# Transformer block with adaptive layer norm and routed experts on one core: another order of the first loads, the first layer norm and the gate rows

**Profile.** How to read it: one execution, slowest core, us unless ns; L and a number is a source line. 1 busy time by engine, 2 the same in 40 slices (tenths; PEclk the granted TensorE clock), 3 DMA queues, 4 the chain that set the end, 5 groups by cost and what they waited for, 6 DMA issues and landing times.

```text
span 273.2 us, 5275 instructions
## 1 busy us (share of the span) xinstructions
PE 247.1 (90%) x1540; PEld 193.8 (71%) x1540; DVE 192.9 (71%) x674; ACT 111.5 (41%) x315; POOL 125.3 (46%) x147
## 2 busy tenths in 40 slices
PE   1689999999999999999999879998999999999940
PEld 1425586869779688797788867545999998776730
DVE  2633679899999999998888895662666655755540
ACT  2025545454372464534727142104444444455520
POOL 1331436341323735825444176350466655775570
PEclk9997999999999999999999997999999999999995
DMA  6999999999000110101139033237888899410000
GB/s 158 300 341 349 321 323 348 345 290 294 3 2 1 60 59 29 61 29 59 60 114 310 2 117 136 99 115 251 254 259 276 264 365 315 132 34 9 10 9 4
DMA packets 32535, 44.44 MB, mean 163 GB/s; under 512 B 4140, under 2 KB 27704, under 8 KB 32248
## 3 DMA queue, kind: packets, MB, share of 16 engines
q1 hardware_dynamic: 28920, 35.65, 42.9%
q0 software_dynamic: 3584, 8.42, 8.6%
HBM read 29.14 MB, written 19.11 MB: 177 GB/s over the span
## 4 chain that ended last, share of the span: by engine, by line
PE 60%; DMA 11%; issue 9%; DVE 9%; POOL 6%; ACT 2%; SPq 0%; POOLq 0%; DVEq 0%
PE bank L651 12%; PE bank L740 8%; DMA out<-tok 7%; PE bank L694 7%; PE bank L672 6%; PE bank L752 5%; POOL out L589 4%; PE bank L681 3%; PE bank L875 3%; PE bank L870 2%; PE bank L899 2%; PE bank L712 2%; PE bank L658 2%; PE bank L616 2%; DMA w_gu<-in_L_wmod 1%
## 5 line engine op out<-in xcount | busy, mean ns | idle before, releaser
L589 POOL DMA_INDIRECT out<-tok x48 | 47.4, 987 | 35.9 <-issue 18.5
L543 POOL TENSOR_TENSOR arena<-arena 128x512 f32<-128x512 f32 x16 | 20.3, 1268 | 45.9 <-issue 36.4
L556 POOL DMA_INDIRECT sorted_rows<-tok,pos_all x32 | 32.0, 1001 | 13.9 <-issue 7.3
L651 PE MATMUL bank<-arena,w_qk 128*128 128x512 f32 x64 | 35.6, 666 | 1.1 <-ACT arena L944 0.9
L740 PE MATMUL bank<-ht,w_sgu 128*128 128x256 f32 x128 | 33.3, 386 | 1.6 <-DVE sh_act_t L1249 0.9
L1381 DVE TENSOR_TENSOR tok<-tok,bank 128x256 f32<-128x256 f32 x48 | 20.1, 420 | 20.0 <-ACT tok L1071 14.6
L870 PE MATMUL bank<-tok,w_gu 128*128 128x128 f32 x256 | 33.9, 275 | 0.0
L899 PEld LDWEIGHTS bank<-arena,tok 128*128 128x128 f32 x192 | 26.4, 191 | 10.0 <-issue 9.0
L870 PEld LDWEIGHTS bank<-tok,w_gu 128*128 128x128 f32 x256 | 31.1, 192 | 0.2 <-issue 0.2
L899 PE MATMUL bank<-arena,tok 128*128 128x128 f32 (+1 forms) x192 | 29.5, 276 | 1.6 <-ACT tok L1076 1.1
L1071 ACT ACTIVATE tok<-bank 128x256 f32<-128x256 f32 x48 | 18.5, 385 | 26.5 <-PE bank L870 17.0
(11 more groups left out here) (137 smaller groups left out, 462.3 us busy)
## 6 DMA issues: line engine op xcount, KB each, us to landing
tok<-sorted_rows SPq DMA_DIRECT2D x48, 192.5 KB, 4.1
sorted_rows<-w_gu SPq DMA_DIRECT2D x1, 6352.5 KB, 24.2
w_gu<-in_L_ffn_routed_gate_w SPq DMA_DIRECT2D x4, 1024.0 KB, 13.1
w_gu<-in_L_ffn_routed_up_w SPq DMA_DIRECT2D x4, 1024.0 KB, 12.1
sorted_rows<-sorted_rows SPq DMA_DIRECT2D x16, 192.5 KB
tok<-in_L_attn_x SPq DMA_DIRECT2D x8, 256.0 KB, 5.3
out<-tok POOLq DMA_INDIRECT x48
tab<-in_table SPq DMA_DIRECT2D x1, 528.5 KB, 4.7
```

What stands on the lines that cost most here:

```text
L543: nc.gpsimd.tensor_tensor(qkt[:, b.k % 2, m], rope_parts[:, 2 * m], rope_parts[:, 2 * m + 1], ALU.add).then_inc(rot_done, 1)
L556: nc.gpsimd.indirect_dma_start(out=sorted_rows, out_offset=bass.IndirectOffsetOnAxis(ap=pos_all[:, b.k, j:j + 1], axis=0), in_=tok[:, b.k, ...
L589: nc.gpsimd.indirect_dma_start(out=out_rows, out_offset=bass.IndirectOffsetOnAxis(ap=rows_in[:, o.k % RING, C_NUM:C_NUM + 1].bitcast(I32), ...
L651: nc.tensor.matmul(to[:, :], w_qk[:, n], ht[:, b.k % 2], start=True, stop=True).then_inc(full, 1)
```

**Old kernel.**

- time, median of 3: 275.99 us (275.37 to 276.71)
- profiled execution, time / span: 274.98 us / 273.2 us
- TensorE busy: 247.1 us, 90% of the span
- VectorE busy: 192.9 us, 71%
- GpSimd busy: 125.3 us, 46%
- ScalarE busy: 111.5 us, 41%
- chain that ended last, by engine: TensorE 60%, DMA 11%, issue 9%, VectorE 9%, GpSimd 6%, ScalarE 2%

**Reference program.**

```python
mod = (_silu(c) @ wmod).reshape(8, 6, 1, -1)
sa, ca, ga, sb, cb, gb = (mod[:, i] for i in range(6))
ga = (2 * (ga >= 0) - 1) * jnp.maximum(jnp.abs(ga), 0.25)
gb = (2 * (gb >= 0) - 1) * jnp.maximum(jnp.abs(gb), 0.25)
h = _layernorm(x) * (1 + ca) + sa
x = x + ga * attention(h, w_q, w_k, w_v)     # rope on q and k, causal softmax over 512 tokens
h = _layernorm(x) * (1 + cb) + sb
x = x + gb * ffn(h, ...)                     # shared SwiGLU + top-1 of 32 routed experts
```

**Modification.** SyncE loads batch 0 of x ahead of the condition's weights, those come in two halves, and ScalarE's queue issues the loads of the projection weights. Each batch of x has a semaphore of its own. VectorE makes the projection weights, the first shift and scale and the first normalised batch ahead of the gates; GpSimd makes the first rstd ahead of its three casts. The gate rows of pair 0 stand behind two projections of batch 0, those of pair 1 at the end of step 0, and those of pairs 2 and 3 in step 1; they use the bank of the router instead of the two banks of the scores.

```diff
--- before.py
+++ after.py
@@ -277,9 +277,10 @@
         s_angles = sem("s_angles")
         s_router = sem("s_router")
         s_cond = sem("s_cond")
+        s_wmod = [sem("s_wmod_first"), sem("s_wmod_rest")]
         s_sel = sem("s_sel")
         s_weights = sem("s_weights")
-        s_x = [sem("s_x_first"), sem("s_x_rest")]
+        s_x = [sem(f"s_x{b}") for b in range(NB)]
         s_shared_w = sem("s_shared_w")
         s_routed_w = sem("s_routed_w")
         s_down_w = [sem(f"s_down_w{n}") for n in range(E // 8)]
@@ -408,19 +409,20 @@
         @block.sync
         def _(sp):
             sp.dma_start(c_cols[:, :], c.rearrange("b d -> d b"), allow_slow_non_contiguous=True).then_inc(s_cond, 16)
-            sp.dma_start(wmod_sb[:, :], wmod).then_inc(s_cond, 16)
-            sp.dma_start(tok[:, 0, :, C_BASE:C_BASE + D], x_tok[:, 0]).then_inc(s_x[0], 16)
-
-            for n, w in enumerate((w_q, w_k, w_v)):
-                sp.dma_start(w_rep[:, n],
-                             w.rearrange("q d h -> q (d h)").unsqueeze(1).broadcast_to([HEAD_D, HEADS, D])
-                             ).then_inc(s_weights, 16)
+
+            def load_x(b):
+                sp.dma_start(tok[:, b, :, C_BASE:C_BASE + D], x_tok[:, b]).then_inc(s_x[b], 16)
+
+            load_x(0)
+            sp.dma_start(wmod_sb[:, 0:3 * D], wmod[:, 0:3 * D]).then_inc(s_wmod[0], 16)
             sp.dma_start(tab[:, 0:C_COS], table[:, 0:C_COS]).then_inc(s_table, 16)
+            sp.dma_start(wmod_sb[:, 3 * D:], wmod[:, 3 * D:]).then_inc(s_wmod[1], 16)
+            sp.dma_start(tab[:, C_COS:], table[:, C_COS:]).then_inc(s_angles, 16)
             sp.dma_start(sel_sb[:, :, :], sel).then_inc(s_sel, 16)
-            sp.dma_start(tab[:, C_COS:], table[:, C_COS:]).then_inc(s_angles, 16)
+            load_x(1)
             sp.dma_start(w_router[:, :], gate_w).then_inc(s_router, 16)
-            for b in range(1, NB):
-                sp.dma_start(tok[:, b, :, C_BASE:C_BASE + D], x_tok[:, b]).then_inc(s_x[1], 16)
+            for b in range(2, NB):
+                load_x(b)
             sp.dma_start(w_sgu[:, 0], sg_w).then_inc(s_shared_w, 16)
             sp.dma_start(w_sgu[:, 1], su_w).then_inc(s_shared_w, 16)
             sp.dma_start(w_sd[:, :, :], sd_w.rearrange("(c p) n -> p c n", p=P)).then_inc(s_shared_w, 16)
@@ -442,7 +444,7 @@
             load_down(0)
             load_down(8)
             sp.wait_ge(rows_full, NB // 2)
-            sp.wait_ge(w_made, 3)
+            sp.wait_ge(w_made, 5)
             sp.wait_ge(blank_kept, 16)
             load_up(E - 8)
 
@@ -509,12 +511,10 @@
                            ).then_inc(ids_made, 1)
             nc.gpsimd.memset(minus_half[:, :], -0.5).then_inc(pool_consts, 1)
             pool.wait_ge(pool_consts, 1)
-            pool.wait_ge(s_table, 16)
-            for made, column in ((ident_b, C_ID), (upper_b, C_UP), (mask_b, C_MASK)):
-                nc.gpsimd.tensor_copy(made[:, :], tab[:, column:column + P]).then_inc(consts_made, 1)
-
-            def rstd_of(b, n):
-
+            def rstd_of(b, n, early=False):
+
+                if b.k == 0 and n == 0 and not early:
+                    return
                 pool.wait_ge(aggr_done, layer_norm_turn(b, n))
                 nc.gpsimd.tensor_scalar(var_eps[:, n], mean_var[:, n, :, 1], EPS, None, ALU.add).then_inc(eps_done, 1)
                 pool.wait_ge(eps_done, layer_norm_turn(b, n))
@@ -568,7 +568,9 @@
                     rotate(b + 1, 0)
                 if in_range(b + -4, NB):
                     scatter(b + -4, 2)
-                if in_range(b + 2, NB):
+                if b.k == -1:
+                    value_weights(At(0))
+                if in_range(b + 2, NB) and b.k >= -1:
                     value_weights(b + 2)
                 if in_range(b + -4, NB):
                     scatter(b + -4, 3)
@@ -576,6 +578,12 @@
                     rotate(b + 1, 1)
                 if in_range(b, NB):
                     rstd_of(b, 1)
+
+            rstd_of(At(0), 0, early=True)
+            pool.wait_ge(s_table, 16)
+            for made, column in ((ident_b, C_ID), (upper_b, C_UP), (mask_b, C_MASK)):
+                nc.gpsimd.tensor_copy(made[:, :], tab[:, column:column + P]).then_inc(consts_made, 1)
+
 
             pool.wait_ge(ids_made, 1)
             batches(step)
@@ -596,24 +604,39 @@
         @block.tensor
         def _(pe):
 
-            pe.wait_ge(s_cond, 32)
-            pe.wait_ge(c_step, 3)
-            for n, part in enumerate((0, 1, 3, 4)):
-                nc.tensor.matmul(BR[:, n * NB:(n + 1) * NB], wmod_sb[:, part * D:(part + 1) * D], c_silu[:, :],
-                                 start=True, stop=True)
-            for n, part in enumerate((2, 5)):
-                last = nc.tensor.matmul(BY[0:NB, n * D:(n + 1) * D], c_silu[:, :], wmod_sb[:, part * D:(part + 1) * D],
-                                        start=True, stop=True)
-            last.then_inc(mod_full, 1)
+            def conditioned(part, wanted):
+
+                pe.wait_ge(c_step, 3)
+                if part == 0:
+                    pe.wait_ge(s_wmod[0], 16)
+                if part == 3:
+                    pe.wait_ge(s_wmod[1], 16)
+                of_part = wmod_sb[:, part * D:(part + 1) * D]
+                if part in (2, 5):
+                    g = BY[0:NB, part // 3 * D:(part // 3 + 1) * D]
+                    last = nc.tensor.matmul(g, c_silu[:, :], of_part, start=True, stop=True)
+                else:
+                    last = nc.tensor.matmul(wanted, of_part, c_silu[:, :], start=True, stop=True)
+                return last
+
+
+            conditioned(0, BR[:, 0:NB])
+            conditioned(1, BR[:, NB:2 * NB]).then_inc(mod_full, 1)
+            conditioned(2, None)
+            conditioned(3, BS[0][:, 0:NB])
+            conditioned(4, BS[0][:, NB:2 * NB])
+            conditioned(5, None).then_inc(mod_full, 1)
 
             def gate_rows_of(n):
 
                 pe.wait_ge(g_step, G_STEPS)
                 pe.wait_ge(s_sel, 16)
-                if n >= 2:
-                    pe.wait_ge(rows_out_done, n - 1)
+                if n == 0:
+                    pe.wait_ge(mod_out, 2)
+                else:
+                    pe.wait_ge(rows_out_done, n)
                 for m in range(2):
-                    last = nc.tensor.matmul(BS[n % 2][:, m * 2 * D:(m + 1) * 2 * D], sel_sb[:, 2 * n + m], g_rows[:, :],
+                    last = nc.tensor.matmul(BR[:, m * 2 * D:(m + 1) * 2 * D], sel_sb[:, 2 * n + m], g_rows[:, :],
                                             start=True, stop=True)
                 last.then_inc(rows_full, 1)
 
@@ -665,7 +688,7 @@
                     pe.wait_ge(rot_done, b.count(2, 2))
                 if b.k == 0 and j < 2:
 
-                    pe.wait_ge(rows_out_done, NB // 2)
+                    pe.wait_ge(mod_out, 4)
                 else:
 
                     pe.wait_ge(exp_done, b.count(TILES, j - 1))
@@ -705,6 +728,7 @@
             def route(b):
                 if b.k == 0:
                     pe.wait_ge(s_router, 16)
+                    pe.wait_ge(rows_out_done, NB // 2)
                 read_out("n2", b)
 
                 pe.wait_ge(rank_step, b.count(5, 0) if b.k else 1)
@@ -796,9 +820,13 @@
                     rank(b + -2)
                 if in_range(b, NB):
                     scores(b, 1)
+                if b.k == 1:
+                    gate_rows_of(2)
                 if in_range(b + 1, NB):
                     project(b + 1, 0)
                     project(b + 1, 1)
+                if b.k == -1:
+                    gate_rows_of(0)
                 if in_range(b, NB):
                     scores(b, 2)
                     probs_turned(b, 0)
@@ -818,18 +846,14 @@
                     second_t(b + -1)
                 if in_range(b + -2, NB):
                     shared_up(b + -2, 3)
-
-            def other_gates():
-                for n in range(1, NB // 2):
-                    gate_rows_of(n)
-
-                pe.wait_ge(mod_out, 2)
-                pe.wait_ge(consts_made, CONSTS)
-
-            gate_rows_of(0)
+                if b.k == 0:
+                    gate_rows_of(1)
+                if b.k == 1:
+                    gate_rows_of(3)
+
             pe.wait_ge(s_table, 16)
-            pe.wait_ge(w_made, 5)
-            batches(step, other_gates)
+            pe.wait_ge(w_made, 4)
+            batches(step, lambda: pe.wait_ge(consts_made, CONSTS))
 
 
 
@@ -921,13 +945,17 @@
 
         @block.scalar
         def _(act):
-            act.wait_ge(s_cond, 32)
+            for n, w in enumerate((w_q, w_k, w_v)):
+                act.dma_start(w_rep[:, n],
+                              w.rearrange("q d h -> q (d h)").unsqueeze(1).broadcast_to([HEAD_D, HEADS, D])
+                              ).then_inc(s_weights, 16)
+            act.wait_ge(s_cond, 16)
             nc.scalar.activation(c_exp[:, :], c_cols[:, :], ACT.Exp, scale=-1.0).then_inc(c_exp_done, 1)
 
```

(76 more changed lines are left out.)

**Outcome.** New time over old: 1.0275, so slower.

The changed kernel takes 283.80 us (283.50 to 284.48); runs of the kernel before beside it take 276.35 us (275.37 to 277.10). The ratio is 1.0275 with an interval of 1.0235 to 1.0315: slower, by about 7.5 us. The profiled execution took 284.48 us with a span of 282.7 us, against 273.2 us of the span before; TensorE is busy 252.9 us, 5.8 us more, with the same 1540 matmuls.

What follows compares the result with a forecast made beforehand. An engine chain bounds the first 30 us, TensorE later. First scores 6.2 us earlier (3.8 and 3.9 removed, 1.5 returned), less 3.2 us for moved pairs: net gain 3.0, 275.99 to 273.0 us, range 270.8 to 275.4.

Steps and rivals of the forecast that it cites:

- their copies on ScalarE have slack: In the later steps where TensorE is full: ScalarE's copies of the three moved gate pairs were claimed to have slack.
- strongest rival: Clock at half speed after first scores, or moved gate copies delaying exponentials in first two steps: each up to 2 us; 277.5.
- the slower side: Whole kernel: the outcome of a slower time, given chance 0.09.
- The first term: At the start: normalising at about 8.4 instead of 11.84, first projection at about 11.3 instead of 15.11; 3.8 us.
- The second term: Ahead of the fourth projection: three later gate pairs removed, 3.9 us; first pair between projections returns 1.5 us.
- The third term: In steps where TensorE is full: three moved gate pairs add about 1.07 us each, 3.2 us in all.

**Why the prediction was wrong.**

**The outcome.** A gain of 3.0 us to 273.0 us was forecast; the kernel became 7.5 us slower, 283.80 against 276.35. The main cause is the place of two gate copies in ScalarE's queue. ScalarE takes its instructions in the order of the program; the copies of gate pairs 1 and 3 stand at the end of steps 0 and 1, ahead of exponentials that were ready, and wait there for matmuls that TensorE does last in its step. ScalarE idled 3.01 and 3.45 us, TensorE then waited 2.21 us twice, and its granted clock fell to half speed for 3.4 and 6.8 us behind the waits. With those two copies alone moved behind the exponentials, the kernel took 276.30 us, level with the kernel before (ratio 1.0036). With only the spreading of the gate rows put into the kernel before, it took 282.13 us. The Trainium skill, "TensorE: Matmul & The Clock Gate", section "Architectural detail: the array is 16× 32×32, not 1× 128×128", calls ScalarE's queue a strict FIFO; the idle 3.01 us with a ready exponential behind the copy agrees.

**The step that failed: "their copies on ScalarE have slack".** The forecast gave no reason for it; ScalarE's share of busy time, 41%, may suggest it. The copies themselves are short, 1.3 us per pair; what costs is what they wait for while something ready stands behind them. A share of busy time says nothing on that; the order of the two queues does, and it was in the diff. The forecast's strongest rival named exponentials held up by gate copies and a fall to half speed, "each up to 2 us", and 277.5 us (twice 2 us on 273.0 would be 277.0); it took them for alternatives, where one causes the other, and gave the slower side 9 in 100.

**The sum of the loss.** From the first scores to the end of batch 1's attention the kernel lost 12.6 us (from 4.3 us ahead to 8.3 us behind). Two waits are 4.4 us. Half of 10.2 us at half speed is 5.1 us. Three gate pairs at 1.06 us are 3.2 us. Together 12.7 us. With the waits filled by needless matmuls the clock stayed at 1.00 and the kernel took 279.54 us, which puts about 3.8 us of the time on the clock alone; in the profiled runs the same stretch of work was 5.0 us shorter, as the half of 10.2 us has it. The Trainium skill, same page, section "HAM oscillation — how this bites in real kernels", tells of a clock that falls at a kernel's repeated waits and of work that then runs at half rate; the trace agrees in kind, at 2.21 us of waiting each time, which is shorter than the waits of that section's example.

**The first term, 3.8 us at the first projection, by an earlier layer norm: right in kind, 2.7 us in size.** The rstd's last operation began at 7.07 us instead of 9.45, but the normalising began at 9.13 instead of the forecast 8.4, because VectorE's weights ahead of it waited for the value weights' load until 7.96 us, 5.35 us behind its issue on ScalarE's queue.

**The second term, three gate pairs taken out from ahead of the first scores, 6.2 us in all with the first term: 4.3 us in size.** In the forecast's own sum 1.1 of the missing 1.9 us are the first term's. TensorE ran at half speed until about 24 us in that run: each projection took 1.9 us (1.0 at full speed), and the gate pair between them 2.0 us instead of the estimated 1.5. With the pairs in the middle of the steps and needless matmuls at the start, which had the clock up when the projections began, the first scores came at 22.16 us, where the forecast put them (22.4). At half speed the first term did not show in the first scores: with the spreading alone, on the old loads and the old layer norm, the first projection began at 14.94 us and the first scores at 24.38, as early as the 24.35 of the whole change. In the stretch from 15 to 21 us the profile gives a granted clock of 1.00 all the same; the lengths of the matmuls are what tells.

**The third term, three pairs at 1.07 us in full steps: right.** With the pairs in the middle of the steps and no wait behind copies, the lead shrank by 1.2 us in step 0 (one pair) and 2.3 us in step 1 (two pairs), and the kernel took 273.83 us (ratio 0.9952). So the forecast's price per pair holds for this placing and not for the one in the diff. Even here the gain was about 1.3 us and not the forecast 3.0: a lead of 4.65 us at the first scores in place of 6.2, less 3.5 us for the pairs. The 273.83 us is near 273.0 because the kernel before itself took 275.22 us beside these runs.

**What the early start is worth.** With the new loads and layer norm, all later pairs between the steps, and needless matmuls that bring the clock up early, the kernel took 270.53 us (ratio to the kernel before 0.9808, interval 0.9764 to 0.9853), and 269.19 us (0.9779, interval 0.9716 to 0.9842) with the gate matmuls on 128 partitions as well; both beat the kernel before and the changed one. Needless matmuls alone, on the kernel before, gave 274.67 us (0.9954, interval 0.9921 to 0.9988). So with needless matmuls on both sides, the new start is worth about 4.1 us. Without needless matmuls its worth is not shown: 275.42 us in the median, over runs from 270.60 to 276.66. In the changed kernel the lead at the first scores was 4.3 us, and the two steps behind it lost 12.6.

**What to carry to other kernels.**

When an instruction that waits is moved into a loop, read on its own queue what stands behind it: place it behind everything that is ready by the time its input comes. Low occupancy of an engine is no slack for an instruction that blocks its queue, and a wait on TensorE costs its own length and, where the clock falls behind it, about as much again (here 4.4 us of waits and about 5 us lost at half speed).

**What the runs showed of the hardware that was not expected.**

- TensorE's clock fell without a pause of the engine. In the kernel with needless matmuls and the pairs between the steps, TensorE was busy 7.00 of 7.00 us from 19 to 26 us, with gate matmuls on 8 partitions at the fall, and the granted clock there was 0.52. With the same matmuls on 128 partitions it was 1.00, but that is one profiled run of each; what counts stays open.
- A wait did not always bring it down. With the pairs in the middle of the steps and needless matmuls, TensorE idled 2.17 us until 19.40 us, and the value matmuls behind it took 1.16 us for eight, where the changed kernel at half speed took 1.91.
- The clock of the start is not the same from run to run. With the same instructions on TensorE up to there, the granted clock from 9 to 12 us was 0.50 in one kernel's profiled run and 1.00 in another's, and three matmuls took 2.93 and 1.56 us.
- Half speed can outlast much work: with all pairs between the steps and no needless matmuls, projections took 1.9 to 2.0 us from 12.55 us on until at least 27.8 us, and the runs of that kernel spread over 6 us (270.60 to 276.66).
- VectorE's normalising of a batch, four instructions, takes 1.11 us at 11.84 us in the kernel before, and 2.37 us at 18.85 us in the kernel with the needless matmuls and the pairs between the steps, while GpSimd adds two halves of the rope (18.79, 1.26 us) and scales value weights (20.01, 0.87 us):

```profile
18.85 2.37 DVE L1204 TENSOR_SCALAR arena<-tok,mean_var,rstd 128x128 f32<-128x128 f32 x4 [0.64 <-POOL rstd L521]
```

```profile
18.79 1.26 POOL L543 TENSOR_TENSOR arena<-arena 128x512 f32<-128x512 f32 x1
20.01 0.87 POOL L532 TENSOR_TENSOR w_value<-w_v_full,gate_rows 128x128 f32<-128x128 f32 x2
```

The Trainium skill, "SBUF — State Buffer", section "Who interferes with whom", says that VectorE's two-port modes, which its one-input arithmetic can enter, and GpSimd exclude each other for whole instructions. The overlap and the doubled length agree with it; no run took the overlap away, so here it is argued and not shown.
